# 7x7 deformable stage: GpSimd weights the odd bands of the transposed source, ScalarE prepares the coming pair's input

## The diff under test

GpSimd takes the weighing of the odd bands, with a semaphore of its own, and VectorE keeps the even ones. What GpSimd did in the stage for the coming pair is moved to ScalarE, except the subtraction that gives the lower half (`low_after`) and the adding of the grid; both now stand between GpSimd's weighings. The normalisation becomes a scale and a bias, which VectorE prepares once for each pair.

```diff
...
-WEIGHED = 2
...
+GRID_BEHIND = 7
+LOW_FIRST, LOW_SECOND = 3, 8
...
+        def normalise_after(e, g, loads):
+            e.wait_ge(s_x.sem, s_x.at(loads * 16))
+            tick(e)
+            for s in range(2):
+                last = e.activation(xin[:, s, :], xin[:, s, :], ACT.Identity, bias=gnb[:, g, 2 + s:3 + s], scale=gnp[:, g, 2 + s, 1:2])
+            last.then_inc(s_hs.sem, 2)
+        def high_after(e, done):
+            e.wait_ge(s_hs.sem, s_hs.at(done + 2))
+            tick(e)
+            for s in range(2):
+                e.copy(hs[:, s, :, :, 0], xin[:, s, :].rearrange("p (a b) -> p a b", a=H)).then_inc(s_hs.sem, 1)
+        def low_after(e, done):
+            for s in range(2):
+                e.wait_ge(s_hs.sem, s_hs.at(done + 3 + s))
+                tick(e)
+                e.tensor_tensor(hs[:, s, :, :, 1], xin[:, s, :].rearrange("p (a b) -> p a b", a=H), hs[:, s, :, :, 0], ALU.subtract).then_inc(s_hp.sem, 1)
+        def chunk_after(e):
+            for s in range(2):
+                for r in range(SIDE):
+                    last = e.copy(h8[:, SIDE * r:SIDE * r + SIDE, s, :, :].rearrange("p c i j -> p i c j"),
+                                  xin[:, s, r * CH * W:(r + 1) * CH * W].rearrange("p (i c j) -> p i c j", i=CH, c=SIDE))
+            last.then_inc(s_h8.sem, 1)
...
+            def weigh(e, q, done):
+                T, r = divmod(q, BANDS)
+                if r < 2:
+                    e.wait_ge(tp.s_dw[T % NDW].sem, tp.s_dw[T % NDW].at(16 * (T // NDW + 1)))
+                if q < BANDS:
+                    used(e, us[q])
+                    tick(e)
+                if q >= NWT:
+                    e.wait_ge(tp.s_m.sem, tp.s_m.at(SIDE * (q - NWT + 1)))
+                e.tensor_tensor(turned7[:, q % NWT, :, :], hkt7[:, SIDE * r:SIDE * r + SIDE, :], dwr[:, T % NDW, :].unsqueeze(1).broadcast_to([P, SIDE, P]),
+                                ALU.mult).then_inc(done.sem, 1)
             def gpsimd(e):
...
+                if g == 2:
+                    grids = {k // SIDE + GRID_BEHIND: c for k, c in evac.items()}
+                    for q in range(TAPS * BANDS):
+                        if q % 2:
+                            weigh(e, q, tp.s_w)
+                        if not final and q == LOW_FIRST * BANDS:
+                            low_after(e, pr * 10 + 10)
+                        if not final and q == LOW_SECOND * BANDS:
+                            low_after(e, pr * 10 + 14)
+                        if q in grids:
+                            gj, unit = blocks[grids[q]]
+                            add_grid(e, gj, unit, q_of(grids[q]), ring_of(grids[q])[1])
                     return
...
             def scalar(e):
...
+                    if g == 2 and not final:
+                        if tap == LOW_FIRST - 1:
+                            normalise_after(e, 0, loads + 1)
+                            high_after(e, pr * 10 + 10)
+                            chunk_after(e)
+                        if tap == LOW_SECOND - 3:
+                            normalise_after(e, 1, loads + 2)
+                        if tap == LOW_SECOND:
+                            filled(e, conv_u[3])
+                            tick(e)
+                            high_after(e, pr * 10 + 14)
+                        if tap == TAPS - 1:
+                            normalise_after(e, 2, loads + 3)
...
             def vector(e):
...
-                            if c == 0 and BANDS * T + r + WEIGHED < BANDS * TAPS:
-                                weigh(BANDS * T + r + WEIGHED)
+                            if c == 0 and r % 2 == 0 and BANDS * T + r + 2 < BANDS * TAPS:
+                                weigh(e, BANDS * T + r + 2, tp.s_we)
...
+                    e.scalar_tensor_tensor(gnb[:], gnp[:, :, :, 0], -1.0, gnp[:, :, :, 1], ALU.mult, ALU.mult).then_inc(s_gn.sem, 1)
...
             def pairs(e, convolve):
...
-                        e.wait_ge(tp.s_w.sem, tp.s_w.at(BANDS * T + r + 1))
+                        ready = tp.s_w if r % 2 else tp.s_we
+                        e.wait_ge(ready.sem, ready.at((BANDS * T + r) // 2 + 1))
```

More of the change, by code:

```diff
@@ L1371, in __init__ @@
         self.s_s, self.s_m, self.s_g = (a.sem(f"{tag}_{n}") for n in ("s", "m", "g"))
-        self.s_w, self.s_dw = a.sem(f"{tag}_w"), [a.sem(f"{tag}_dw{i}") for i in range(NDW)]
-        self.all = [*self.s_pp, self.s_ab, self.s_nh, self.s_rx, self.s_ry, self.s_s, self.s_m, self.s_g, self.s_w, *self.s_dw]
+        self.s_we, self.s_w, self.s_dw = a.sem(f"{tag}_we"), a.sem(f"{tag}_w"), [a.sem(f"{tag}_dw{i}") for i in range(NDW)]
+        self.all = [*self.s_pp, self.s_ab, self.s_nh, self.s_rx, self.s_ry, self.s_s, self.s_m, self.s_g, self.s_we, self.s_w, *self.s_dw]
 ITEMS_OF = {K: SIDE * SIDE if K in QUARTERED else BANDS * SIDE for K in KS}
@@ L1823, in layer1 @@
         gnp = a.sb("gnp", [P, G3, 4, 2])
+        gnb = a.sb("gnb", [P, G3, 4])
         base = a.sb("base", [M7, G3])
@@ L2335, in sync @@
                         if tap >= NDW:
-                            e.wait_ge(tp.s_w.sem, tp.s_w.at(BANDS * (tap - NDW + 1)))
+                            e.wait_ge(tp.s_w.sem, tp.s_w.at(BANDS // 2 * (tap - NDW + 1)))
+                            e.wait_ge(tp.s_we.sem, tp.s_we.at(BANDS // 2 * (tap - NDW + 1)))
                         read_weights(e, tap, tp.s_dw[tap % NDW])
@@ L2369, in sync @@
                             load_x(e, 2, after)
-                    if g == 2 and tap == 4 and not final:
+                    if g == 2 and tap == LOW_FIRST + 2 and not final:
                         e.wait_ge(s_hp.sem, s_hp.at(pr * 6 + 8))
@@ L2386, in sync @@
                         e.wait_ge(ahead.sem, ahead.at(LOADS_OF[KS[nxt]]))
-            def gpsimd(e):
-                if final:
+            def weigh(e, q, done):
[9 more added lines that the diff above has]
+                                ALU.mult).then_inc(done.sem, 1)
@@ new lines, in gpsimd @@
+            def gpsimd(e):
+                if g == 2:
+                    grids = {k // SIDE + GRID_BEHIND: c for k, c in evac.items()}
+                    assert final or len(grids) == len(blocks) and max(grids) < TAPS * BANDS
+                    for q in range(TAPS * BANDS):
[8 more added lines that the diff above has]
+                            add_grid(e, gj, unit, q_of(grids[q]), ring_of(grids[q])[1])
@@ L2390, in gpsimd @@
                     return
-                gns = [[gnp[:, gr, 2 * (g == 2) + s, :] for s in range(2)] for gr in range(G3)]
+                gns = [[gnp[:, gr, s, :] for s in range(2)] for gr in range(G3)]
                 if g == 0 and not far and pr > 0:
-                    e.wait_ge(prev.s_w.sem, prev.s_w.at(TAPS_OF[K7] * BANDS))
+                    e.wait_ge(prev.s_w.sem, prev.s_w.at(TAPS_OF[K7] * BANDS // 2))
+                    e.wait_ge(prev.s_we.sem, prev.s_we.at(TAPS_OF[K7] * BANDS // 2))
+                    e.wait_ge(s_hs.sem, s_hs.at(pr * 10 + 10))
@@ L2394, in gpsimd @@
                     pad_sums(e)
                 if g == 0:
-                    e.wait_ge(s_gn.sem, s_gn.at(pr + 1))
+                    e.wait_ge(s_gn.sem, s_gn.at(2 * pr + 2))
                     tick(e)
-                if g == 2:
-                    normalise_pair(e, 0, gns, loads + 1, pr * 10 + 10)
-                    pad_stacked(e, pr * 10 + 10)
                 filled(e, us[UNITS_H - 1])
                 tick(e)
[L2403 to L2406, removed]
@@ L2407, in gpsimd @@
-                if g == 2:
-                    chunk_normalised(e)
-                elif g == 0:
+                e.wait_ge(s_pw.sem, s_pw.at(stage * 4 + 4))
+                tick(e)
+                e.memset(acc[:], 0.0).then_inc(tp.s_g.sem, 1)
+                if g == 0:
                     chunk(e, 1, gns, loads + 1)
@@ L2413, in gpsimd @@
                 for c, (gj, unit) in enumerate(blocks):
[L2414 to L2422, removed]
                     add_grid(e, gj, unit, q_of(c), ring_of(c)[1])
@@ L2470, in add_up @@
                         e.scalar_tensor_tensor(total, G, dwc[:, g, tap:tap + 1], total, ALU.mult, ALU.add).then_inc(tp.s_g.sem, 1)
[L2472 to L2480, removed]
                 def pair(T):
@@ L2551, in vector @@
                     e.tensor_copy(gnp[:, :, 2:4, :], sh["gn"][:, :, ds(after, 2), :]).then_inc(s_gn.sem, 1)
+                    e.wait_ge(s_gn.sem, s_gn.at(2 * pr + 1))
+                    tick(e)
+                    e.scalar_tensor_tensor(gnb[:], gnp[:, :, :, 0], -1.0, gnp[:, :, :, 1], ALU.mult, ALU.mult).then_inc(s_gn.sem, 1)
                 for j in range(UNITS_H):
@@ L2559, in vector @@
                 if K not in QUARTERED:
[L2560 to L2563, removed]
+                    weigh(e, 0, tp.s_we)
                     for T in range(TAPS):
```

## The program it belongs to

```python
def deform_depthwise(x, offsets, w, K, pad):
    def sample(py, px):
        y0 = jnp.floor(py); x0 = jnp.floor(px); dy = py - y0; dx = px - x0
        return (corner(y0, x0, (1 - dy) * (1 - dx)) + corner(y0, x0 + 1, (1 - dy) * dx)
                + corner(y0 + 1, x0, dy * (1 - dx)) + corner(y0 + 1, x0 + 1, dy * dx))
    def body(acc, inp):                     # one tap
        o_k, w_k, ky_k, kx_k = inp
        py = gy[None] + ky_k + o_k[:, 0]
        px = gx[None] + kx_k + o_k[:, 1]
        return (acc + sample(py, px) * w_k[None, :, None, None], None)

def deform_block(x, ow, ob, dw, pw, pb, K):
    offsets = conv2d(x, ow, ob, K // 2)     # 2*K*K offset planes
    out = deform_depthwise(x, offsets, dw, K, K // 2)
    return conv2d(out, pw, pb, 0)
...
x = x + _L1_conv_ref(_gn(x), ...)           # x: 8 images, 384 channels, 32 x 32
```

## The kernel as it stood

| | us |
|---|---|
| median of 3 runs | 6018.26 (6014.56 to 6025.16) |
| the profiled execution's own time | 6012.73 |
| its span in the trace | 6010.9 |
| PE busy | 5372.6 (89%) |
| DVE busy | 4679.6 (78%) |
| ACT busy | 3537.6 (59%) |
| POOL busy | 704.6 (12%) |

### Profiler output for the unedited kernel

One profiled execution on the slowest core, in us unless ns is written; L12 is line 12 of the kernel. 1 busy time (PEld: TensorE's weight loads), 2 busy tenths in 40 slices (PEclk: granted clock), 3 DMA queues, 4 the chain that ended last, 5 costly groups with the idle time before them and its releaser, 6 DMA issues. The chain is left out here.

```text
span 6010.9 us, 116422 instructions
## 1 busy us (share of the span) xinstructions
PE 5372.6 (89%) x44140; PEld 3740.3 (62%) x44140; DVE 4679.6 (78%) x10427; ACT 3537.6 (59%) x4799; POOL 704.6 (12%) x848
## 2 busy tenths in 40 slices
PE   5999999999996898899988999889999996999798
PEld 2545545555442566777667775677756885555698
DVE  5988888888885699878898788987889995434333
ACT  2767767767772576556676566756667883211242
POOL 2111111111101102101121011030110000000000
PEclk9999999999998999999999999999999998999898
DMA  4212211211212454224643245532355333111798
GB/s 153 62 46 65 63 57 53 69 52 51 71 39 80 119 138 106 66 62 101 157 110 76 63 102 127 131 77 64 85 131 140 82 85 108 42 43 42 188 238 199
DMA packets 198318, 562.40 MB, mean 94 GB/s; under 512 B 64454, under 2 KB 78974, under 8 KB 167344
## 3 DMA queue, kind: packets, MB, share of 16 engines
q1 hardware_dynamic: 173408, 504.14, 33.2%
q0 software_dynamic: 24320, 50.37, 3.4%
HBM read 441.49 MB, written 62.15 MB: 84 GB/s over the span
## 5 line engine op out<-in xcount | busy, mean ns | idle before, releaser
L2618 PE MATMUL b_near_p<-b_near_work,b_near_hkt 64*128 64x160 f32 (+34 forms) x17600 | 1309.7, 301 | 134.2 <-DVE b_near_work L2495 120.2
L2618 PEld LDWEIGHTS b_near_p<-b_near_work,b_near_hkt 64*128 64x128 f32 x17600 | 1214.9, 192 | 250.6 <-DVE b_near_hkt L2479 110.4
L2441 ACT ACTIVATE b_near_work<-b_near_work,b_near_mcol 128x448 f32<-128x448 f32 (+8 forms) x944 | 537.9, 641 | 996.2 <-DVE b_near_work L2495 539.0
L2495 DVE TENSOR_TENSOR b_near_work<-b_near_work 128x224 f32<-128x224 f32 (+22 forms) x3200 | 917.1, 345 | 0.6
L2673 PE MATMUL b_near_p<-b_near_work,b_near_hkt 64*128 64x196 f32 (+16 forms) x8704 | 666.3, 302 | 104.3 <-DVE b_near_acc L2470 99.0
L2673 PEld LDWEIGHTS b_near_p<-b_near_work,b_near_hkt 64*128 64x128 f32 x8704 | 598.7, 191 | 247.5 <-DVE b_near_work L2587 209.8
L614 DVE TENSOR_REDUCE a_nm<-a_p_x 128x1 f16<-128x1024 f32 x512 | 625.8, 1222 | 156.1 <-PE a_p_x L466 149.3
L539 ACT ACTIVATE a_ex<-a_p_t 128x1024 f32<-128x1024 f32 x512 | 524.2, 1024 | 367.2 <-PE a_p_t L477 366.1
L2479 DVE TENSOR_TENSOR b_near_hkt<-b_near_room,b_near_dwr 128x512 f32<-128x512 f32 x800 | 558.9, 699 | 194.0 <-PE b_near_p L2618 189.1
L2445 ACT ACTIVATE b_near_work<-b_near_work,b_near_mrow 128x448 f32<-128x448 f32 (+7 forms) x1344 | 709.8, 607 | 0.0
L2470 DVE SCALAR_TENSOR_TENSOR b_near_acc<-b_near_p,b_near_dwc,b_near_acc 128x323 f32<-128x323 f32 (+14 forms) x1088 | 622.6, 575 | 49.9 <-PE b_near_p L2673 48.1
(11 more groups left out here) (250 smaller groups left out, 6295.1 us busy)
## 6 DMA issues: line engine op xcount, KB each, us to landing
b_near_work<-sampling_positions_near SPq DMA_DIRECT2D x272, 512.0 KB, 6.7
b_near_work<-sampling_positions_near SPq DMA_DIRECT2D x400, 256.0 KB, 4.8
d_win<-merged_kernels SPq DMA_DIRECT2D x192, 263.0 KB, 6.9
b_near_xin<-x SPq DMA_DIRECT2D x21, 1024.0 KB, 5.6
a_xr<-in_x SPq DMA_DIRECT2D x12, 1536.0 KB, 6.6
a_xh<-in_x SPq DMA_DIRECT2D x9, 1536.0 KB, 6.6
x<-a_xr SPq DMA_DIRECT2D x9, 1536.0 KB, 5.7
b_near_xr<-x SPq DMA_DIRECT2D x13, 1024.0 KB, 17.2
```

Of the source, the lines that this page charges most:

```text
L2441: last = e.activation(rx[:, u, xo[c]:xo[c + 1]].rearrange("p (a b) -> p a b", a=H), pp[:, b, 1, :].rearrange("p (a b) -> p a b", a=H)[:, : ...
L2495: e.tensor_tensor(S7[:, k % NS7, 0:(r1 - r0) * w].rearrange("p (a b) -> p a b", b=w), rx[:, u, xo[c]:xo[c + 1]].rearrange("p (a b) -> p a ...
L2618: last = e.matmul(ps[n][:, s, :].rearrange("p (a b) -> p a b", b=W)[:, a0 - 16 * n:z0 - 16 * n, c0:c1], turned7[64 * s:64 * s + 64, (BANDS ...
```

## Expected

VectorE was taken to set the pace in the four 7x7 passes; 45 us in the last and 60 in the other three gave 6018 + 105, about 6123 us. Predicted 6120 us, 8 in 10 between 6050 and 6190.

## On the chip

Change in run time: +2.0%.

The kernel takes 6138.96 us (median of 4 runs, 6135.08 to 6149.29) against 6016.41 us for the kernel before, run beside it: a ratio of 1.0205, 95% interval 1.0187 to 1.0223, or 123 us more. The profiled execution has a span of 6135.3 us, 124.4 us more than before.

A forecast was written before the change was run, and what follows sets the result against it.

The forecast's parts named there:

- The mechanism: In the 7x7 passes GpSimd and VectorE take turns: a two-input GpSimd instruction holds VectorE for about 0.9 us.
- The hold: In the 7x7 passes, each weighing moved to GpSimd keeps VectorE out for an estimated 0.9 to 1.25 us.
- The net price: Each weighing moved in the 7x7 passes costs VectorE 0.3 to 0.65 us net, say 0.45.
- The sum: Four 7x7 passes: 45 us in the last plus 60 in the others, 6018 + 105, about 6123 us.
- The other three passes: 7x7 passes with convolutions: some hold falls into waits for TensorE, so 20 us each, 60 together.
- ScalarE's new work: Normalising, rounding and chunking fit into ScalarE's idle time (269 of 444 us busy) apart from a few microseconds.
- The way to the other side: 7x7 passes: hold much shorter or in VectorE's waits; VectorE sheds 40 us last, 15 each other; about 5935 us; chance 0.11.

## Afterwards

### Why the prediction was right

The kernel became 123 us slower because a GpSimd product with two inputs keeps VectorE's two-input products out for 1.06 us, while taking a weighing off VectorE saves it 0.60 us. The number that shows it: with VectorE doing all its weighings and GpSimd making the same 100 products a pass for nobody, the last of the four 7x7 passes, which has no convolutions beside it, grew from 339.9 to 445.7 us. With all weighing back on VectorE and the rest of the change kept, the kernel took 6022.28 us, against 6138.96 with the change and 6015 to 6016 before.

- The mechanism was forecast from one place in the trace before, where GpSimd's adding of the grid began during a weighing and the next four VectorE products took 2.01 us instead of about 1.1. That reading held. "SBUF — State Buffer" in the Trainium skill, section "SBUF: two separate sides", has the same rule: the shared pair of ports is an exclusive lock, taken by a VectorE instruction with two SBUF inputs against a GpSimd one that reads SBUF. The trace agrees on both halves: GpSimd products lengthened VectorE's products from 332 to 417 ns, and with GpSimd only filling the odd bands with zeros, which reads nothing, they stayed at 332.
- The hold was put at 0.9 to 1.25 us and measured 1.06 where VectorE sets the pace. The net price, taken as 0.45 us a weighing, was 0.53 in the last pass (392.5 against 339.9 us with all weighing on VectorE): 45 us forecast, 53 measured.
- The sum took all of those 45 us as longer work of VectorE. In the trace VectorE works only 15 us longer in that pass and stands 38 us more, waiting for TensorE, whose matmuls in turn wait 40 us for VectorE's products and 12 us for GpSimd's weighings. So a part of the holds falls into waits that the change itself makes. With room for eight weighted bands instead of four, VectorE hardly waits in this pass with the weighing moved or not; there the move costs 46.0 us, 100 times 1.06 less 0.60. The price of a weighing was right; some 7 us of waits stood in no term.
- The other three passes were put at 20 us each, 60 together, since part of the hold would fall into VectorE's waits for TensorE. They grew by 31, 21 and 23 us, 75 together, of which 63 come from the moved weighing and about 12 from what went to ScalarE. Of the hold, measured by the products made for nobody, 79 to 86 us in a pass landed here, against 106 in the last: the waits took up a fifth to a quarter.
- ScalarE's new work was to fit into its idle time apart from a few microseconds. With all weighing back on VectorE the three passes were 11.5 us longer than before, and the kernel by a ratio of 1.0009 (0.9999 to 1.0019), which bears that out.
- The way to the other side was a hold much shorter than thought, with about 5935 us. Where GpSimd held nothing (fills in the place of products) the kernel did come to 5909 us, so the forecast depended on the right term. That the figure is near is chance: the last pass shed 24 us and not 40, because TensorE then set the pace, and the others 26 and not 15.
- What the sum did not see: a part of VectorE's waits for TensorE came from the ring of four weighted bands. With eight places and all weighing on VectorE the kernel took 5923 us. With eight places the moved weighing costs 28 to 29 us in each pass with convolutions instead of 19 to 23: the fewer waits there are, the more of a hold counts.

### What to carry to other kernels

Before moving elementwise work from VectorE to GpSimd, look in the trace for a place where both run two-input instructions at once, and compare the hold with what the move saves; a busy share of 12% on GpSimd says nothing about the room that it has. Prove a hold with an instruction that nobody waits for. One that reads nothing and takes as long tells whether that length alone makes the engine late; what an instruction loses while it is kept out is not in that test. And when deepening a buffer helps the changed kernel, deepen it in the kernel without the change too, before giving the gain to the change's cause.

### What was not expected of the hardware

GpSimd's products often run long: 2178 ns on average in the last pass after the change and 3009 where GpSimd makes products that nobody waits for, against 1.25 us for an add of the same size in the kernel before. In the timeline of that run, a record begins at 5101.01 us and three take 9.95 us, while VectorE's weighings keep their 0.68 us until 5106.68:

```profile
5101.01 9.95 POOL L2448 TENSOR_TENSOR b_near_dcv<-b_near_room,b_near_dwr 128x512 f32<-128x512 f32 x3 [1.48 <-PE b_near_p L2688]
...
5104.98 0.68 DVE L2433 TENSOR_TENSOR b_near_hkt<-b_near_room,b_near_dwr 128x512 f32<-128x512 f32 x1
...
5106.68 1.77 DVE L2433 TENSOR_TENSOR b_near_hkt<-b_near_room,b_near_dwr 128x512 f32<-128x512 f32 x1
5108.37 3.37 DVE L2563 TENSOR_TENSOR b_near_work<-b_near_work 128x182 f32<-128x182 f32 x4
```

The first of the three records lasts 6.89 us. As the rows read, GpSimd stands for more than 5 us before its instruction gets in, beside a VectorE that goes from one two-input instruction to the next. Why it gets in when it does was not tried.

Not every GpSimd instruction that reads SBUF is seen to hold VectorE up for as long as it runs. In the kernel before, two normalisations with one tensor input took GpSimd 13.48 us, and VectorE's weighings inside them took the usual time:

```profile
2343.04 13.48 POOL L1871 TENSOR_SCALAR b_near_xin<-b_near_xin,b_near_gnp 128x1024 f32<-128x1024 f32 x2 [45.09 <-DMA b_near_xin<-x]
...
2350.56 0.69 DVE L2479 TENSOR_TENSOR b_near_hkt<-b_near_room,b_near_dwr 128x512 f32<-128x512 f32 x1
...
2352.02 0.69 DVE L2479 TENSOR_TENSOR b_near_hkt<-b_near_room,b_near_dwr 128x512 f32<-128x512 f32 x1
```

An instruction that kept VectorE out from its start to its end could not leave these at 0.69 us. A later pair of the same form took 8.05 us, so in the first pair it may be GpSimd that waits. But the later pair did lengthen the first weighing beside it, to 1.37 us, and not the next:

```profile
2690.16 8.05 POOL L1871 TENSOR_SCALAR b_near_xin<-b_near_xin,b_near_gnp 128x1024 f32<-128x1024 f32 x2 [41.77 <-PE b_near_p L1888]
...
2690.53 1.37 DVE L2479 TENSOR_TENSOR b_near_hkt<-b_near_room,b_near_dwr 128x512 f32<-128x512 f32 x1 [1.26 <-PE b_near_p L2618]
...
2692.79 0.68 DVE L2479 TENSOR_TENSOR b_near_hkt<-b_near_room,b_near_dwr 128x512 f32<-128x512 f32 x1
```

So this form too can hold VectorE, for a part of its length; no run took this apart.
